# A second score unit of chunk 1 in the up products' PSUM banks, with new instruction orders on all engines

### What does this kernel compute?

```python
def _swiglu(x, w1, w2, w3):
    return jax.nn.silu(x @ w1) * (x @ w3) @ w2
...
    scores = jnp.einsum('bhqd,bhkd->bhqk', qh, kh) / jnp.sqrt(jnp.float32(Hd))
    attn = jax.nn.softmax(scores, axis=-1)
    out = jnp.einsum('bhqk,bhkd->bhqd', attn, vh)
...
    scores = jax.nn.softmax(logits.astype(jnp.float32), axis=-1)
    _, sel = jax.lax.top_k(scores + expert_bias[None, :], K)
...
x = x + jnp.tanh(g_xattn[0]) * _L0_xattn_ref(_layernorm(x, axis=-1), ctx_1024, ctx_1024, ...)
x = x + jnp.tanh(g_ffn[0]) * _L0_ffn_ref(_layernorm(x, axis=-1), ...)
```

### What does the change do?

Unit 5 (chunk 1, `w = 1`) writes its scores to A13 instead of SC. The waits of the score units on `p_ready` follow from this: units 2 to 6 now wait for the probabilities of the unit two before them, the later ones for those of the unit just before. The first up products of chunk 0 wait for 12 `probs` instructions instead of 8, that is, for unit 5. The lists of calls of all five engines (with the DMA queue) are new; nearly every call stays within a few places of where it was. No call is added or taken away. The hunks of the banks and the waits are shown in full, and of the lists the parts for the stretch in which chunk 1's scores are made; the lists differ in the same way up to the end.

```diff
@@ -150,7 +150,7 @@
 
         def score_banks(n, w):
 
-            return A13 if n == 0 and w % 2 else SC
+            return A13 if 4 * n + w in (1, 3, 5) else SC
 
         def kv_bank(n, hf):
             return (Y0, AV[1])[hf] if n == 0 else M0
@@ -384,42 +384,42 @@
             spread_max(0, 3)
             spread_max(1, 0)
             inverse_root(2, 0)
-            residual_in(1)
             split_low1(0)
             spread_max(1, 1)
             inverse_root(0, 1)
             add_keys(1, 0)
+            spread_max(1, 2)
+            residual_in(1)
+            inverse_root(3, 0)
             split_low3(0)
-            spread_max(1, 2)
             spread_max(1, 3)
+            residual_in(2)
+            split_low3(1)
             split_low1(1)
             add_keys(1, 1)
-            split_low3(1)
-            split_low1(2)
-            residual_in(2)
             spread_max(2, 0)
             split_low3(2)
             weigh(0, 1)
-            inverse_root(3, 0)
             weigh(0, 2)
...
@@ -585,23 +585,23 @@
             spread_q(1, 2, None)
             spread_q(1, 3, None)
             probs(0, 2, 0)
+            split_high1(0)
             probs(0, 2, 1)
             keys_out(1, 0)
-            split_high1(0)
             split_high3(0)
+            split_high3(1)
             probs(0, 3, 0)
             probs(0, 3, 1)
             values_out(1, 0)
+            keys_out(1, 1)
+            values_out(1, 1)
             probs(1, 0, 0)
             probs(1, 0, 1)
-            keys_out(1, 1)
-            split_high3(1)
-            values_out(1, 1)
             probs(1, 1, 0)
             probs(1, 1, 1)
             x2_norm(0)
-            split_high1(1)
             x2T_out(0)
+            split_high3(2)
             x_norm(2)
             probs(1, 2, 0)
...
@@ -909,198 +909,198 @@
             batch_max(0, 0)
             quad_max(0, 1)
             batch_max(0, 1)
+            x_stats(2)
+            x_stats(3)
+            norm_var(2, 0)
             bias_out()
-            x_stats(2)
-            norm_var(2, 0)
             quad_max(0, 2)
             batch_max(0, 2)
-            x_stats(3)
+            norm_var(3, 0)
             quad_max(0, 3)
+            inverse(0, 0)
             batch_max(0, 3)
-            inverse(0, 0)
             normalise(0, 0)
+            residual(0, 0)
             inverse(0, 1)
+            x2_stats(0, 0)
             normalise(0, 1)
-            residual(0, 0)
             quad_max(1, 0)
             residual(0, 1)
             batch_max(1, 0)
+            x2_stats(0, 1)
             inverse(0, 2)
+            inverse(0, 3)
             normalise(0, 2)
-            inverse(0, 3)
-            x2_stats(0, 0)
-            x2_stats(0, 1)
+            normalise(0, 3)
+            quad_max(1, 1)
             residual(0, 2)
-            normalise(0, 3)
-            x2_stats(0, 2)
-            quad_max(1, 1)
             batch_max(1, 1)
             residual(0, 3)
+            x2_stats(0, 2)
             x2_stats(0, 3)
             norm_var(0, 1)
-            norm_shift(2, 0)
             norm_shift(0, 1)
-            norm_var(3, 0)
             quad_max(1, 2)
             batch_max(1, 2)
+            norm_shift(2, 0)
             x2_low(0)
             inverse(1, 0)
-            normalise(1, 0)
             logits(0)
             logit_max(0)
             logit_diff(0)
             inverse(1, 1)
+            normalise(1, 0)
             exp_sum(0)
             silu(0, 0)
+            norm_shift(3, 0)
+            exp_inverse(0)
...
@@ -1195,11 +1195,9 @@
                     pe.wait_ge(q_ready, 2 * COLT * (n + 1) if n else COLT)
                 if n == 0 and w == 2:
                     pe.wait_ge(q_ready, 2 * COLT)
-                if n == 0 and w > 1:
+                if 1 < u < 7:
                     pe.wait_ge(p_ready, 2 * (u - 1))
-                if n == 1 and w == 0:
-                    pe.wait_ge(p_ready, 2 * (u - 1))
-                if n == 1 and w > 0 or n > 1:
+                if u > 6:
                     pe.wait_ge(p_ready, 2 * u)
                 to, q, k = score_banks(n, w), q_blk[n % 2], kT[n % 2]
                 for t in range(2):
@@ -1300,7 +1298,7 @@
                 if e == 0:
                     pe.wait_ge(x2l_ready, n + 1)
                 if n == 0 and e == 0:
-                    pe.wait_ge(p_ready, 8)
+                    pe.wait_ge(p_ready, 12)
                 if n == NCH - 1 and e == 1:
                     pe.wait_ge(p_ready, 8 * NCH)
                 elif at:
@@ -1389,12 +1387,12 @@
             project_out(0, 1)
             attention(0, 2)
             attention(0, 3)
+            scores(1, 1)
+            keys_values(1, 1)
+            project_out(0, 2)
+            project_out(0, 3)
             shift(1, 0, 0)
             shift(1, 0, 1)
-            project_out(0, 2)
-            scores(1, 1)
-            keys_values(1, 1)
-            project_out(0, 3)
             shift(1, 1, 0)
             shift(1, 1, 1)
             scores(1, 2)
@@ -1407,135 +1405,135 @@
             up1(0, 0)
             turn_x(2, None)
             scores(1, 3)
-            project_out(1, 0)
             queries(2, None)
             up1(0, 1)
             up3(0, 0)
+            project_out(1, 0)
+            project_out(1, 1)
             shift(1, 3, 0)
             shift(1, 3, 1)
-            project_out(1, 1)
             keys_values(2, 0)
             up3(0, 1)
             up1(0, 2)
             scores(2, 0)
+            keys_values(2, 1)
             attention(1, 2)
-            keys_values(2, 1)
             attention(1, 3)
+            down(0, 0)
+            shift(2, 0, 0)
+            shift(2, 0, 1)
             up3(0, 2)
             up1(0, 3)
-            shift(2, 0, 0)
-            shift(2, 0, 1)
-            down(0, 0)
-            up3(0, 3)
             scores(2, 1)
...
```

More of the change, by code:

```diff
@@ L303, in _ @@
             gates_to_all(2, 1)
-            store(1)
+            store(0)
             gates_to_rows(3)
@@ L307, in _ @@
             gates_to_all(3, 1)
+            store(2)
             gates_to_all(3, 3)
-            store(2)
             gates_to_all(3, 2)
-            store(0)
+            store(1)
             store(3)
@@ L412, in _ @@
             spread_max(2, 3)
+            residual_in(3)
+            add_keys(2, 1)
             weigh(0, 6)
-            add_keys(2, 1)
             weigh(0, 7)
@@ L615, in _ @@
             spread_q(2, 3, None)
+            tanh_half(0, 1)
             probs(1, 3, 0)
+            split_high1(1)
             probs(1, 3, 1)
-            split_high1(2)
             keys_out(2, 0)
+            values_out(2, 0)
             tanh_half(0, 2)
[L621 to L625, removed]
             probs(2, 0, 0)
             probs(2, 0, 1)
+            x_norm(3)
+            tanh_half(0, 3)
+            keys_out(2, 1)
+            values_out(2, 1)
+            split_high1(2)
             tanh_half(0, 4)
@@ L634, in _ @@
             x2T_out(1)
-            x_norm(3)
+            tanh_half(0, 7)
             probs(2, 2, 0)
-            tanh_half(0, 7)
-            router_exp(1)
             probs(2, 2, 1)
             xT_out(3, None)
+            tanh_half(0, 8)
+            router_exp(1)
             spread_q(3, 0, None)
-            tanh_half(0, 8)
             spread_q(3, 1, None)
             spread_q(3, 2, None)
-            probs(2, 3, 0)
-            probs(2, 3, 1)
             spread_q(3, 3, None)
             tanh_half(1, 0)
+            probs(2, 3, 0)
             keys_out(3, 0)
+            probs(2, 3, 1)
+            tanh_half(1, 1)
             values_out(3, 0)
-            tanh_half(1, 1)
             tanh_half(1, 2)
+            keys_out(3, 1)
+            values_out(3, 1)
             probs(3, 0, 0)
-            keys_out(3, 1)
             probs(3, 0, 1)
             tanh_half(1, 3)
+            tanh_half(1, 4)
             probs(3, 1, 0)
             probs(3, 1, 1)
-            tanh_half(1, 4)
             tanh_half(1, 5)
-            values_out(3, 1)
             tanh_half(1, 6)
             x2_norm(2)
+            probs(3, 2, 0)
             tanh_half(1, 7)
             x2T_out(2)
-            probs(3, 2, 0)
+            probs(3, 2, 1)
             tanh_half(1, 8)
-            probs(3, 2, 1)
             router_exp(2)
@@ L675, in _ @@
             tanh_half(2, 3)
+            tanh_half(2, 4)
             x2_norm(3)
-            tanh_half(2, 4)
+            tanh_half(2, 5)
             x2T_out(3)
-            tanh_half(2, 5)
             tanh_half(2, 6)
@@ L952, in _ @@
             inverse(1, 1)
+            normalise(1, 0)
             exp_sum(0)
             silu(0, 0)
+            norm_shift(3, 0)
+            exp_inverse(0)
             quad_max(1, 3)
-            exp_inverse(0)
             batch_max(1, 3)
+            expert_score(0)
             normalise(1, 1)
[L959 to L962, removed]
             expert_bias(0)
             compare(0)
+            hidden(0, 0)
+            silu(0, 1)
```

(210 more changed lines are left out.)

39 lines of the change are left out of this document (17 added, 22 removed).

### What does the profiler show before the change?

The page is one execution under the profiler, slowest core; times in us unless marked ns, Lnnn a source line. Parts: engine busy times, 40 slices in busy tenths (PEclk is TensorE's granted clock), DMA queues, the critical chain, the costliest instruction groups (busy, mean ns, idle before and its releaser), DMA issues. The chain is left out here.

```text
span 180.1 us, 6187 instructions
## 1 busy us (share of the span) xinstructions
PE 165.5 (92%) x2616; PEld 132.8 (74%) x2616; DVE 140.7 (78%) x311; ACT 84.8 (47%) x178; POOL 91.1 (51%) x77
## 2 busy tenths in 40 slices
PE   7878999769979999799999999999999799999992
PEld 7855676448756787587777878787867688788992
DVE  1559678747789897959888888989998669998541
ACT  3099976485594804774654135723111533223110
POOL 0226224774249599533714396717806355305880
PEclk9999999996999999999999999999999999999999
DMA  5995000000000670000000920000039100029601
GB/s 158 271 417 196 4 9 5 4 0 4 4 0 7 214 256 4 2 0 5 4 0 25 357 96 5 0 5 0 4 107 350 74 0 0 4 67 268 250 2 58
DMA packets 5595, 14.56 MB, mean 81 GB/s; under 512 B 1088, under 2 KB 1472, under 8 KB 5568
## 3 DMA queue, kind: packets, MB, share of 16 engines
q1 hardware_dynamic: 5136, 13.71, 21.7%
q10 hardware_dynamic: 432, 0.47, 1.3%
HBM read 13.06 MB, written 1.11 MB: 79 GB/s over the span
## 5 line engine op out<-in xcount | busy, mean ns | idle before, releaser
L360 POOL TENSOR_TENSOR hg<-h,gates 128x512 f32<-128x512 f32 x32 | 41.1, 1291 | 32.3 <-DVE h L864 17.7
L502 ACT ACTIVATE th<-A 128x512 f32<-128x512 f32 x32 | 19.1, 598 | 47.6 <-PE A L1296 47.5
L326 POOL TENSOR_TENSOR m_exp<-rest_in,m_all 128x512 fp32r<-128x512 f32 x16 | 16.8, 1048 | 34.5 <-DVE m_all L741 34.1
L1341 PEld LDWEIGHTS Y<-W,hg 128*128 128x128 f32 x256 | 31.7, 191 | 3.0 <-issue 1.3
L1341 PE MATMUL Y<-W,hg 128*128 128x128 f32 x256 | 33.4, 278 | 0.0
L852 DVE SCALAR_TENSOR_TENSOR sl<-th,A 128x512 f32<-128x512 f32 x32 | 21.8, 680 | 7.1 <-ACT th L502 7.0
L864 DVE SCALAR_TENSOR_TENSOR h<-A,sl 128x512 f32<-128x512 f32 x32 | 21.8, 682 | 2.6 <-PE A L1296 2.3
L731 DVE TRANSPOSE_TENSOR_REDUCE m_part<-SC 128x32 f32<-128x1024 f32 x14 | 17.4, 1243 | 5.7 <-PE SC L1214 5.7
L493 ACT ACTIVATE P<-SC 128x512 f32<-128x512 f32 x28 | 15.6, 606 | 10.6 <-PE SC L1225 10.6
L1214 PE MATMUL SC<-q_blk,kT 32*32 32x128 f32 x896 | 16.3, 272 | 2.9 <-ACT P L493 1.7
L1214 PEld LDWEIGHTS SC<-q_blk,kT 32*32 32x32 f32 x896 | 12.5, 103 | 6.7 <-issue 3.7
(11 more groups left out here) (125 smaller groups left out, 313.0 us busy)
## 6 DMA issues: line engine op xcount, KB each, us to landing
gates<-gate_rows SPq DMA_DIRECT2D x16, 512.0 KB, 5.3
W<-in_w SPq DMA_DIRECT2D x3, 576.0 KB, 9.5
xc<-in_x SPq DMA_DIRECT2D x4, 256.0 KB, 8.5
out_y<-x SPq DMA_DIRECT2D x4, 256.0 KB, 6.9
ctxT<-in_ctx_t SPq DMA_DIRECT2D x3, 256.0 KB, 9.6
rest_in<-in_rest_w SPq DMA_DIRECT2D x1, 454.0 KB, 6.8
ctxT<-in_ctx_t ACTq DMA_DIRECT2D x1, 256.0 KB, 4.8
first_in<-in_first_w ACTq DMA_DIRECT2D x1, 133.0 KB, 3.4
```

The costliest lines, as they stand in the source:

```text
L326: pool.tensor_tensor(m_exp[u % 2][:].rearrange("p (k c) -> p k c", c=QUAD), eye.unsqueeze(1).to_broadcast([D, 16, QUAD]), m_all[u % 2][:, ...
L360: pool.tensor_tensor(hg[j % GATED][:], h[at % ACTS][:], gates[n % 2][:, e - 1, :], ALU.mult)\
L502: act.activation(th[at % 2][:], up_bank(n, e, 0), ACT.Tanh, scale=0.5).then_inc(th_ready, 1)
L1341: last = pe.matmul(Y0[:, t * D:(t + 1) * D], hidden[:, t * D:(t + 1) * D], W2[:, e, :], start=(e == SHARED and t == 0), stop=(e == EXPERTS ...
```

### What were the times without the change?

| what | value |
|---|---|
| time, median of 2 runs | 183.29 us (182.2 to 184.39) |
| the profiled execution | 181.91 us, of which the span is 180.1 us |
| TensorE busy (matmul) | 165.5 us, 92% |
| VectorE busy | 140.7 us, 78% |
| GpSimd busy | 91.1 us, 51% |
| ScalarE busy | 84.8 us, 47% |
| mean granted TensorE clock | 0.99 |

### What was expected?

The prediction took TensorE, busy 92% of the span, to bound the kernel. Idle time 1.5 us, clock 0.9 us and reordered rest 0.5 us made -2.9 us: 183.3 to 180.4 us, range 177.6 to 183.4.

### What happened to the run time?

The kernel now needs 1.8% more time.

| | before | changed |
|---|---|---|
| time, median | 182.15 us (10 executions) | 186.22 us (11 executions) |
| ratio to before, 95% interval | | 1.018 (1.0125 to 1.0235) |
| the profiled execution, its span | 181.91 us, 180.1 us | 184.28 us, 182.5 us |
| TensorE busy | 165.5 us | 167.4 us |
| VectorE busy | 140.7 us | 140.1 us |

The changed kernel is slower by 1.8%. Its executions do not all show the same mean granted clock: it is 0.972 to 0.98 in five of the twelve on record (183.75 to 184.55 us) and 0.943 to 0.963 in the other seven (185.78 to 189.22 us); the profile shows one of the former.

The account below looks back on a forecast made before the run.

Parts of the forecast that it names:

- The term of the bank: At 30 to 40 us, unit 5 in A13 takes 1.5 us off TensorE's 3.2 us idle; chain starts 1 to 1.5 us sooner.
- The clock term: Right behind 30 to 40 us, the clock may stay high, a little over half likely: 0.9 of 1.7 us saved.
- the term for the reordered rest: In the rest of the kernel, the new orders take 0.5 us off the other waits.
- The rival in the prediction: At 120 to 140 us, VectorE routing ahead of `silu` and `hidden` stops TensorE, three 1.3 us waits: 185.7 us; slower-by-over-2% chance 0.07.

### Why was the prediction wrong?

The prediction took the time to fall by 2.9 us, to 180.4 us: 1.5 us from waits around the second score unit of chunk 1, 0.9 us from a clock that stays high, 0.5 us from the new orders elsewhere. The time rose by 1.8% (interval 1.25 to 2.35%), from a median of 182.15 us to one of 186.22 us.

**The main cause.** The new instruction orders away from the bank change lose more than the bank change gains, at two places above all. At both TensorE stops for one to two microseconds, and in many executions its clock is low behind the stop. Most of the loss is this clock: the changed kernel reaches a mean granted clock of 0.98 at best, and takes about as long as the kernel before where that one has the same clock (medians 184.3 and 184.0 us at 0.978 to 0.981); but the kernel before was at 0.987 or above in 32 of the 48 executions taken beside the experiments, at 182.5 us.

- *At 126 to 134 us.* VectorE's `same_and_lower(2)`, a 128x256 multiply of the router whose two inputs lie in SBUF, now starts while GpSimd adds P into P_sum. It takes 2.60 us and ends 0.28 us after the add; before, it met the end of a `weigh` and took 1.01 us, and the add met a call behind `hidden(2, 0)`. Now `hidden(2, 0)` stands behind the long instruction, the up product `up3(2, 1)` waits 1.90 us for it, and then the clock is granted at 0.50 until 134 us. The stage from the logits of chunk 2 to those of chunk 3 takes 31.15 instead of 28.71 us. With GpSimd's add moved behind the next `weigh`, the same VectorE instruction took 0.42 us and the whole kernel went from 1.018 to 1.0025 of the time before; with `hidden(2, 0)` moved ahead of it, to 1.0055. In the changed kernel with the old start the same 1.90 us wait came without the low clock, and the stage took 29.05 us: of the 2.44 us, 2.10 are the clock.
- *At the start.* The new lists put the second half of chunk 0's queries ahead of the first scores, and TensorE waits 1.17 us for the transposed x at 9.7 us. In two of the four profiles taken with this start the clock is then at 0.50 for some 7 us from 12 or 13 us on, which costs 1.7 and 2.5 us up to the turn of chunk 0's x2. The changed kernel's own profile shows no low clock there, but seven of its twelve executions have a mean granted clock of 0.943 to 0.963 against 0.979 in the profile. With the old start and nothing else, all twelve executions had 0.979 or more, and the ratio fell from 1.018 to 1.0044. How much of that is the start alone stays open, since the low clock at 131 us was missing from that kernel's profile too. That the wait makes the clock fall is argued, not shown: the old start has a wait of 1.06 us there and no low clock in four profiles.

**The term of the bank was right.** The chain from chunk 0's last residual to x2l starts and ends 1.12 us earlier, and the first up product starts at 43.52 instead of 44.65 us; the prediction had said 1 to 1.5 us. The bank with the orders around it alone made the kernel faster: 0.986 (0.979 to 0.992) of the time before, or 0.994 by the medians of all executions. At the same mean granted clock it is 0.992, and in that kernel's profile x2l starts 1.04 us earlier. So the rival, that the bank binds A13 and the first up products to a late unit and costs time, falls. The bank and the orders around it were not run apart, so the share of each is not shown.

**The clock term was wrong.** The prediction gave a little over half to the clock staying high behind 40 us and booked 0.9 us. The low stretch moved with the work: by the stretches of the profile it cost (1 - 0.92) x 10 + (1 - 0.81) x 5 = 1.75 us after, against 0.34 x 5 = 1.7 us before, since TensorE now waits 1.36 us for the norm of x2 just ahead of it instead of 1.32 and 0.38 us for probabilities and the norm. Shortening the sum of the idle time did not take away the stop. Nothing is gained here. In the six profiles with the bank change the same wait of 1.35 to 1.48 us for this norm was followed by no low clock once, by a loss of 1.7 us three times and of 3.4 us twice.

**The step that failed is the term for the reordered rest.** It was booked as -0.5 us without a row to carry it. Behind the first up product the traces show +1.33, -0.47, +2.44 and +0.23 us in the four stages, together +3.5 us in the profile (0.8 us of the first is a call moved over from the second), and the start adds its low clock in part of the executions. Behind the old start and the old bank, these new lists cost 0.8%; behind the new start and the new bank they cost 1.018 - 0.997 = 2.1%. The two differ, so the parts do not simply add: how much the collision costs depends on when it comes, and whether the clock falls behind it.

**The rival in the prediction was the right mechanism, with too small a chance.** It said that routing work put ahead of `hidden` on a VectorE that is busy 19.29 of 20 us at 120 to 140 us would stop TensorE at the single-buffered up products, and gave 185.7 us by three waits of 1.3 us. The new list does put three more routing instructions (`expert_bias(2)` and the two of `compare(2)`) between `silu(2, 0)` and `hidden(2, 0)`. But it was one such wait of 1.90 us, so that 185.7 us lies near the measured 186.22 us by luck. What made the wait dear was not in the sum: the 2.1 us of low clock behind it, and that VectorE's routing instructions vary from 0.42 to 2.60 us with what GpSimd does. Before, `same_and_lower` took 0.42, 0.41, 1.01 and 0.42 us in the four chunks; after, 2.27, 2.61, 2.60 and 0.42 us. The kernel before had long ones as well, in other calls: `ahead` took 2.64 us in chunk 0 and 1.98 us in chunk 2 beside such an add, without a long wait of TensorE behind it.

On that variation the Trainium skill's page "SBUF — State Buffer", section "Who interferes with whom", says that a VectorE instruction with two SBUF inputs contends with a GpSimd instruction that reads SBUF, that the ports they share are an exclusive lock, and that the order of issue decides which of the two is blocked. The trace agrees: `same_and_lower(2)` started 0.04 us after GpSimd's add, ended 0.28 us after it, and took 0.42 us with the add elsewhere.

**What stays open.** Of the +1.33 us between the logits of chunks 0 and 1, 0.8 us is `up1(0, 7)`, which the new list has ahead of the logits of chunk 1, and which the next stage then lacks. The other 0.5 us were not isolated. `same_and_lower(0)` is long there (2.27 us against 0.42), but the kernel before had `ahead(0)` held for 2.64 us in its place. TensorE's longest wait there is 1.63 us, for the norm of chunk 1's x2. Why the clock falls behind some stops and not behind others of the same length is not settled either.

### What carries over to other kernels?

When a change brings a new order for the whole program, price the order by itself, stage by stage, and keep it apart from the change: here the change with the orders next to it was worth about 1%, and the new orders elsewhere cost more than 2%. A call's cost in a list depends on what another engine does at that moment, so look which VectorE instructions with two SBUF inputs would meet a long GpSimd instruction, and put what TensorE waits for ahead of them. A stop of TensorE is to be priced with the clock that may fall behind it, which cost more here (2.1 us) than the stop of 1.90 us.

### What did the runs show of the hardware?

- One VectorE multiply of 128x256 took 0.41 to 2.62 us with the same operands, by whether a GpSimd instruction was under way. Tiny ones are held as well: the 128x4 `shift_by` at 71.06 us took 2.34 us (0.16 us at 45.91 us), beside another add into P_sum from 71.00 to 73.38 us.
- A wait of 1.90 us was followed by three to four microseconds at the lower clock level in two profiles, and by no fall in a third, with the same instructions around it; a wait of 2.00 us for P_sum was followed by none. So the price of the same stop differed by 2.1 us between profiles. The Trainium skill's page "TensorE: Matmul & The Clock Gate", section "A second HAM failure mode: psum-queue depth-cycling", tells of a kernel in which frequent short idle times between groups of matmuls made the clock swing between its two levels. Here the fall came behind one stop of 1.90 us in two profiles, and did not come in the other two.
